# Cross-attention of a decoder block: where each quad's weighing of values stands among the scores on TensorE

## Chip, cores and metric

One core of a Trainium2 chip. The metric is device time of one launch in microseconds (us), the median of several runs; lower is better.

## What is computed

One pre-norm decoder block on x of 8 x 256 x 512 in float32. Three parts add to x in turn: causal self-attention with 16 heads of 32, cross-attention over a context, and a mixture of 16 experts (top 4) with two shared ones. The part that the change touches is the cross-attention. Cut to what matters, with b = 8 batches, 16 heads of 16 dimensions, and the 512 model dimensions taking the place of a sequence:

```python
q = rotary(Wq @ LN(x) + bq)          # per batch 256 x 512, 16 heads
k = rotary(Wk @ ctx + bk)
v = Wv @ ctx + bv
scores = einsum('bdhn,bdhm->bhnm', q, k) / sqrt(16)
prob = softmax(scores, axis=-1)
x2 = einsum('bhnm,bdhm->bdhn', prob, v)
x = x + Wm @ x2 + bm
```

## The kernel before, in words

The kernel is written engine by engine: each engine has its own list of instructions, run in order, and semaphores join the lists. `cross_attention` (L817) works as a software pipeline over the batches. `turns` (L895) calls `turn(t, ...)` for t = -2 to 8. Turn t attends to batch t (flag `attend`), finds the maxima of batch t + 1 (`maxima`), projects q and k of batch t + 2 (`projects`), normalises batch t + 3 (`pairs`) and makes the output projection of batch t - 1 (`ends`). So attention proper fills turns 0 to 7; turns 1 to 5 have every kind of work but for normalising, which stops after turn 4; turn 6 has no projections of q and k, turn 7 only attends and ends.

A turn has 16 **quads** (qd = 0 to 15). A quad stands for one quarter of the rows (kt = qd % 4) of one group of four heads (qd // 4). Its work for each of k = 0 to 3:

- `score` (L943, matmul L951): a 128 x 512 tile of scores of batch t + 1 into one of three PSUM banks `sc`. VectorE (DVE) takes its row maximum (`maximum`, L1044, instruction L1047). A score waits until the maximum three scores back is taken.
- `transposed_score` (L954, matmul L963): a transposed score tile of batch t for the quad after this one (qd + 1) into one of three banks `st`. It holds the maximum already as an additional row. ScalarE (ACT) takes the exponential into `pt` (`exponent`, L1188, instruction L1193). A transposed score waits until the exponential three back is done.
- The two use opposite halves of the array's rows and run side by side.

`weigh_values` (L966, matmul L976) then multiplies the four exponentials of a quad by the values: eight float32 matmuls in four column tiles into the one bank `pv`, summed over four quads (kt = 0 to 3). It waits for the quad's fourth exponential (L971), and at kt = 0 for VectorE to have emptied `pv` (`turned_out`, L973). VectorE does that in `turn_weighed` (L1054, L1056), behind the first maximum of quads 0, 4, 8 and 12; `invert`, `divide` and `turn_back` stand behind the second, third and fourth maximum of the same quad.

Other work is put between the quads. On TensorE, behind the scores of a quad: `project` in quads 0, 2, 6, 8 (six matmuls), `project_out` in quads 3 and 4 (twelve, L936), `turn_maxima` in quads 5, 7, 9, 13 (four small transposes, L927), `values` in quads 10, 11, 12, 14 (six of 256 columns, L921). Most of them share one bank, `proj`, in the fixed order USERS (L829): each waits until the one before it was copied out (`emptied`). The copies are `out` on ScalarE (L1166, L1170), in quads 1, 3, 7, 9 between its second and third exponential; `residual` on VectorE (L1079, L1081), in quads 4 and 5; `keep_values` (L1074) in quads 11, 12, 13, 15; `keep_maxima` on ScalarE (L1184). VectorE also makes `swap` (L1028, L1034) in quads 2, 4, 8 and 10 and `normalise` (L1010) in quad 11. GpSimd (POOL) rolls the projected tiles (L1246 to L1250) and makes the low part of the weighed result (L1258), which in quad 2 stands behind a roll in its queue and is what the first output projection waits for.

Before the change the call of `weigh_values(b, qd)` is the last of a quad, behind the projections.

Of the kernel before, what the change touches and what calls it, by code (L numbers as in the profile page):

```python
# [71 lines left out]
def split_product(nc, out, lhs, rhs, chunks, part=0, parts=1):  # L72

    total = chunks * len(PRODUCTS)
    last = None
    for m in range(part * total // parts, (part + 1) * total // parts):
        c, (a, b) = m // len(PRODUCTS), PRODUCTS[m % len(PRODUCTS)]
        last = nc.tensor.matmul(out, lhs(a, c), rhs(b, c), start=(m == 0), stop=(m == total - 1),  # L78
                                skip_group_check=parts > 1)
    return last  # L80
# [736 lines left out]
def cross_attention(nc, x_sb, moments, root_sems, identh, entry, ctx_dram, we_dram, we_pairs):  # L817
# [19 lines left out]
    with ExitStack() as ctx:  # L837
# [54 lines left out]
        def projected(u, e):  # L892
            return proj[:, :] if e or u == 0 else sc[:, u - 1, :]

        def turns(turn):  # L895

            for t in range(-2, B + 1):
                turn(t, 0 <= t < B, 0 <= t + 1 < B, 0 <= t + 2 < B, 0 <= t + 3 < B, 0 <= t - 1 < B)

        @block.tensor  # L900
        def _(pe):
            def free(what, b, k):

                n = before[what, b, k]
                if n:
                    pe.wait_ge(emptied, n)

            def project(u, e):

                side, oc = u // 2, u % 2  # L910
                if u == 0:
                    pe.wait_ge(x_low, 2 * e + 2)
                if u == 2:
                    pe.wait_ge(c_low, e + 1)
                if e:
                    free("project", e, u)
                split_product(nc, projected(u, e), lambda a, k: w[:, a, side, k, oc * P:(oc + 1) * P],
                              (lambda p, k: xn[:, p, k, :]) if side == 0 else (lambda p, k: cx[:, e % 2, p, k, :]),
                              CC).then_inc(filled, 1)

            def values(kt, c):  # L921

                free("values", c, kt)
                split_product(nc, proj[:, 0:CH], lambda a, k: cx[:, c % 2, a, k, kt * P:(kt + 1) * P],
                              lambda p, k: w[:, p, 2, k, :], CC).then_inc(filled, 1)

            def turn_maxima(g, c):  # L927

                pe.wait_ge(neg_ready, GROUPS * c + g + 1)
                free("maxima", c, g)  # L930
                mtp = proj[0:4, 0:G // 2].bitcast(F16)
                for t in range(4):
                    last = nc.tensor.transpose(mtp[:, t * P:(t + 1) * P], nm[:, g, t, :], identh[:, :])
                last.then_inc(filled, 1)

            def project_out(oc, b):  # L936

                pe.wait_ge(y_low, GROUPS * b + GROUPS)
                free("out", b, oc)
                split_product(nc, proj[:, :], lambda a, k: wm[:, a, k, oc * P:(oc + 1) * P],  # L940
                              lambda p, k: yt[:, p, k, :], GROUPS).then_inc(filled, 1)

            def score(c, qd, k):  # L943

                m, pair, qt = 4 * (QUADS * c + qd) + k, 2 * (qd // 4) + k // 2, qd % 4
                if qd == 0 and k == 0:
                    pe.wait_ge(stacked, 16 * 12 * (c + 1))
                if m >= RING:
                    pe.wait_ge(maxed, m - RING + 1)
                rows = slice(64 * (k % 2), 64 * (k % 2) + ROWS)  # L950
                nc.tensor.matmul(sc[:, m % RING, :], qs[rows, c % SLOTS, pair, qt * P:(qt + 1) * P],  # L951
                                 ks[rows, c % SLOTS, pair, :], start=True, stop=True).then_inc(score_done[k % 2], 1)

            def transposed_score(b, qd, k):  # L954

                m, pair, kt = 4 * (QUADS * b + qd) + k, 2 * (qd // 4) + k // 2, qd % 4
                if kt == 0 and k == 0:
                    pe.wait_ge(row_loaded[qd // 4], 32 * (b + 1))
                if m >= RING:
                    pe.wait_ge(exp_done, m - RING + 1)  # L960
                a = 1 - k % 2
                rows = slice(64 * a, 64 * a + ROWS + 1)
                nc.tensor.matmul(st[:, m % RING, :], ks[rows, b % SLOTS, pair, kt * P:(kt + 1) * P],  # L963
                                 qs[rows, b % SLOTS, pair, :], start=True, stop=True).then_inc(st_done[a], 1)

            def weigh_values(b, qd):  # L966

                hq, kt = qd // 4, qd % 4
                if qd == 0:
                    pe.wait_ge(emptied, before["values", b, 3] + 1)  # L970
                pe.wait_ge(exp_done, 4 * (QUADS * b + qd) + 4)  # L971
                if kt == 0 and GROUPS * b + hq:
                    pe.wait_ge(turned_out, GROUPS * b + hq)  # L973
                for j in range(4):
                    h = 2 * hq + j // 2 + PAIRS * (1 - j % 2)
                    last = nc.tensor.matmul(pv[j * 32:(j + 1) * 32, :], va[:, b % 2, kt, h, :],  # L976
                                            pt[:, (4 * qd + j) % 8, :], start=(kt == 0),
                                            stop=(kt == 3), skip_group_check=True, tile_position=(0, j * 32))
                last.then_inc(pv_done, 1)

            def turn(t, attend, maxima, projects, pairs, ends):
                b, c, e = t, t + 1, t + 2
                for qd in range(QUADS):
                    for k in range(4):
                        if attend and qd + 1 < QUADS:
                            transposed_score(b, qd + 1, k)
                        if maxima and qd + 1 == QUADS:
                            transposed_score(c, 0, k)
                        if maxima:
                            score(c, qd, k)  # L990
                    if projects and qd in (0, 2, 6, 8):
                        project((0, 2, 6, 8).index(qd), e)
                    if attend and qd == 7:
                        turn_maxima(3, b)
                    if ends and qd in (3, 4):
                        project_out(qd - 3, b - 1)
                    if maxima and qd in (5, 9, 13):
                        turn_maxima(qd // 4 - 1, c)
                    if maxima and qd in (10, 11, 12, 14):
                        values((10, 11, 12, 14).index(qd), c)  # L1000
                    if attend:
                        weigh_values(b, qd)
            turns(turn)

        @block.vector
# [1095 lines left out]
```

## Time and profile before

| | us |
|---|---|
| median of 3 runs | 1715.42 (1713.96 to 1721.19) |
| the profiled execution, its own time | 1717.24 |
| span of that execution, first to last instruction | 1715.5 |
| mean granted clock of TensorE | 0.928 of full |
| busy: TensorE, VectorE, ScalarE, GpSimd | 1460.0, 1044.3, 620.4, 692.6 |

The span is 1.7 us shorter than the execution's own time, which holds what lies around it. Times inside the trace are from the span's start. Cross-attention's attending turns run from 491 to 987 us of it. Busy times of engines overlap, so they don't add up to the span. In rows of the timeline, the bracket is how long the engine had been idle before the row, and who released it.

### The profile page before, as it was taken

How to read it: one execution, taken by the hardware profiler on the slowest of the kernel's cores; microseconds unless marked ns; L12 is line 12 of the kernel's file. 1: busy time of each engine (PE TensorE's matmuls, PEld its weight loads, DVE VectorE, ACT ScalarE, POOL GpSimd, SP SyncE). 2: the span in 40 equal slices, each digit the busy share in tenths (PEclk: the TensorE clock that was granted, in tenths of full speed). 3: DMA queues.
4: the chain of work that ended last, by engine and by line, in shares of the span. 5: the costliest groups of instructions: out<-in, count | busy, mean ns of one | idle time of the engine just before them, and what ended most of it. 6: DMA issues, size and time to landing. Idle time of an engine off the chain costs nothing. (4 is left out here: it accounts for less than half of the span.)

```text
span 1715.5 us, 28867 instructions
## 1 busy us (share of the span) xinstructions
PE 1460.0 (85%) x9520; PEld 691.3 (40%) x9521; DVE 1044.3 (61%) x1795; ACT 620.4 (36%) x1107; POOL 692.6 (40%) x696
## 2 busy tenths in 40 slices
PE   4689999882878888888888859998999999999987
PEld 2345455450212222222222235445555555556443
DVE  6446465656868778778788566433545445534576
ACT  4232323142257657665666754111111111111211
POOL 1101010025744534344330123656746465746474
PEclk9899999986579989998999968999999999999999
DMA  5954364605542113122120014457655656653465
GB/s 205 271 135 151 91 192 122 208 2 123 157 115 61 32 44 62 44 44 53 25 47 2 1 54 187 171 177 233 175 152 157 170 142 177 167 169 86 139 200 182
DMA packets 196727, 211.25 MB, mean 123 GB/s; under 512 B 89952, under 2 KB 162208, under 8 KB 196128
## 3 DMA queue, kind: packets, MB, share of 16 engines
q1 hardware_dynamic: 167840, 125.89, 27.6%
q0 software_dynamic: 18016, 64.76, 12.2%
q10 hardware_dynamic: 10784, 19.47, 3.1%
q8 instruction: 50, 0.82, 0.2%
q14 instruction: 37, 0.30, 0.1%
HBM read 101.09 MB, written 88.87 MB: 111 GB/s over the span
## 5 line engine op out<-in xcount | busy, mean ns | idle before, releaser
L1047 DVE TENSOR_REDUCE ca_mx<-ca_sc 128x1 f32<-128x512 f32 x512 | 325.7, 678 | 107.6 <-PE ca_sc L951 106.9
L1193 ACT ACTIVATE ca_pt<-ca_st 128x512 f32<-128x512 f32 x512 | 264.5, 595 | 113.1 <-PE ca_st L963 113.1
L78 PE MATMUL re_ab<-fx_w,fx_xt 128*128 x1800 | 296.1, 315 | 10.7 <-DMA fx_xt<-slot_rows 4.4
L951 PE MATMUL ca_sc<-ca_ks,ca_qs 48*128 48x512 f16 x512 | 188.5, 423 | 43.3 <-DMA ca_ks<-ca_scratch 25.0
L78 PEld LDWEIGHTS re_ab<-fx_w,fx_xt 128*128 128x128 f16 x1800 | 173.5, 98 | 109.0 <-issue 13.6
L963 PE MATMUL ca_st<-ca_qs,ca_ks 49*128 49x512 f16 x512 | 173.3, 398 | 48.9 <-ACT ca_pt L1193 41.7
L78 PE MATMUL re_yp<-fx_w,re_ht 128*128 (+1 forms) x666 | 156.0, 379 | 0.0
L976 PE MATMUL ca_pv<-ca_pt,ca_va 128*32 128x512 f32 x1024 | 144.0, 627 | 1.0 <-DVE ca_turned L1056 0.5
L963 PEld LDWEIGHTS ca_st<-ca_qs,ca_ks 49*128 49x128 f16 x512 | 42.4, 95 | 245.3 <-ACT ca_pt L1193 154.7
L78 PE MATMUL sh_ab<-fx_xn,sh_pair 128*128 (+3 forms) x576 | 129.2, 387 | 3.8 <-PEq L1729 3.4
L1882 ACT ACTIVATE re_gate<-re_ab 128x352 f32<-128x352 f32 x75 | 34.8, 464 | 244.4 <-PE re_ab L78 191.3
L756 POOL TENSOR_TENSOR sa_yt<-sa_yf,sa_yt 128x512 f16<-128x512 f32 x16 | 18.5, 1156 | 252.1 <-ACT sa_yt L690 252.1
L1909 DVE TENSOR_TENSOR re_hp<-re_hf,re_hp 128x352 f16<-128x352 f32 x75 | 78.4, 1045 | 42.2 <-ACT re_hp L1884 42.2
L1258 POOL TENSOR_TENSOR ca_yt<-ca_yf,ca_yt 128x512 f16<-128x512 f32 x32 | 37.0, 1157 | 163.3 <-ACT ca_yt L1182 163.3
L1907 DVE TENSOR_TENSOR re_hf<-re_ab,re_gate 128x352 f32<-128x352 f32 x75 | 39.4, 525 | 103.3 <-PE re_ab L78 103.3
L1246 POOL TENSOR_TENSOR ca_tf<-ca_tf,home 128x512 f32<-128x512 f32 x32 | 40.9, 1278 | 146.0 <-DVE ca_rf L1034 146.0
L1918 DVE COPY re_ht<-re_ht_ps 128x768 f16<-128x768 f16 x74 | 41.3, 558 | 93.7 <-PE re_ht_ps L1841 93.7
L1884 ACT ACTIVATE re_hp<-re_hf 128x352 f16<-128x352 f32 x75 | 37.2, 496 | 161.4 <-DVE re_hf L1907 161.4
L78 PE MATMUL sa_proj<-sa_xn,sa_w 128*128 128x512 f16 x384 | 90.6, 391 | 5.0 <-DVE home L579 3.9
L1950 POOL DMA_INDIRECT fx_rows<-slot_outs,fx_index x64 | 73.9, 1155 | 51.2 <-POOLq L1729 28.6
L78 PEld LDWEIGHTS re_yp<-fx_w,re_ht 128*128 128x128 f16 (+1 forms) x666 | 65.1, 98 | 68.9
L78 PEld LDWEIGHTS sh_ab<-fx_xn,sh_pair 128*128 128x128 f16 (+1 forms) x576 | 61.9, 108 | 69.9 <-issue 8.8
(252 smaller groups left out, 2453.1 us busy)
## 6 DMA issues: line engine op xcount, KB each, us to landing
slot_rows<-sa_zeros SPq DMA_DIRECT2D x12, 1792.0 KB, 15.5
slot_outs<-re_ys ACTq DMA_DIRECT2D x74, 256.0 KB, 2.1
fx_rows<-in_we POOLq DMA_DIRECT2D x28, 544.0 KB, 4.5
fx_first_raw<-in_we POOLq DMA_DIRECT2D x24, 544.0 KB, 4.4
sa_scratch<-home SPq DMA_DIRECT2D x16, 512.0 KB, 3.7
ca_scratch<-ca_qk SPq DMA_DIRECT2D x64, 128.0 KB, 1.8
sa_qs<-sa_scratch SPq DMA_DIRECT2D x12, 512.0 KB, 7.0
sa_ks<-sa_scratch SPq DMA_DIRECT2D x12, 512.0 KB, 7.0
```

What stands on the lines that cost most here:

```text
L78: last = nc.tensor.matmul(out, lhs(a, c), rhs(b, c), start=(m == 0), stop=(m == total - 1), skip_group_check=parts > 1)
L951: nc.tensor.matmul(sc[:, m % RING, :], qs[rows, c % SLOTS, pair, qt * P:(qt + 1) * P], ks[rows, c % SLOTS, pair, :], start=True, stop=True ...
L963: nc.tensor.matmul(st[:, m % RING, :], ks[rows, b % SLOTS, pair, kt * P:(kt + 1) * P], qs[rows, b % SLOTS, pair, :], start=True, stop=True ...
L976: last = nc.tensor.matmul(pv[j * 32:(j + 1) * 32, :], va[:, b % 2, kt, h, :], pt[:, (4 * qd + j) % 8, :], start=(kt == 0), stop=(kt == 3), ...
L1047: nc.vector.reduce_max(mx[:, qd // 4, qd % 4, 2 * a + jj:2 * a + jj + 1], sc[:, m % RING, :], AX.X).then_inc(maxed, 1)
L1193: nc.scalar.activation(pt[:, (4 * qd + k) % 8, :], st[:, m % RING, :], ACT.Exp, scale=SCALE).then_inc(exp_done, 1)
L1246: nc.gpsimd.tensor_tensor(tf[:, u, :], tf[:, u, :], freq[:, 0, :], ALU.mult).then_inc(rolled, 1)
L1884: nc.scalar.activation(hp[:, s, 0, :], hf[:, s, :], ACT.Copy).then_inc(h_high, 1)
L1907: nc.vector.tensor_tensor(hf[:, s, :], ab[:, s, 1, 0:I], gate[:, s, :], ALU.mult).then_inc(h_ready, 1)
L1909: nc.vector.tensor_tensor(hp[:, s, 1, :], hf[:, s, :], hp[:, s, 0, :], ALU.subtract).then_inc(h_low, 1)
L1918: nc.vector.tensor_copy(ht[:, s, :, :], ht_ps[:, 0:2 * IC, :]).then_inc(ht_ready, 1)
L1950: nc.gpsimd.indirect_dma_start(out=yg[:, m % RING, :], out_offset=None, in_=slot_outs, in_offset=bass.IndirectOffsetOnAxis(ap=route["index ...
```

## The change

The call moves, on TensorE's list alone. In a quad it now stands ahead of the third pair of scores (k == 2) rather than behind everything. No instruction, wait or buffer is added or taken away.

```diff
                 for qd in range(QUADS):
                     for k in range(4):
+                        if k == 2 and attend:
+                            weigh_values(b, qd)
                         if attend and qd + 1 < QUADS:
                             transposed_score(b, qd + 1, k)
...
                     if maxima and qd in (10, 11, 12, 14):
                         values((10, 11, 12, 14).index(qd), c)
-                    if attend:
-                        weigh_values(b, qd)
```

## Rows read from the trace of the kernel before

**Rows 1.** The page, part 1: busy time and share of each engine.

```profile
PE 1460.0 (85%) x9520; PEld 691.3 (40%) x9521; DVE 1044.3 (61%) x1795; ACT 620.4 (36%) x1107; POOL 692.6 (40%) x696
```

**Rows 2.** The page, part 5: groups: busy, mean ns, idle before, releaser.

```profile
L1047 DVE TENSOR_REDUCE ca_mx<-ca_sc 128x1 f32<-128x512 f32 x512 | 325.7, 678 | 107.6 <-PE ca_sc L951 106.9
L1193 ACT ACTIVATE ca_pt<-ca_st 128x512 f32<-128x512 f32 x512 | 264.5, 595 | 113.1 <-PE ca_st L963 113.1
```

**Rows 3.** Windows: us, PE, PEld, DVE, ACT, POOL busy, granted clock, DMA share, GB/s.

```profile
699.58:767.28 67.70, 56.37 (x345) 16.69 (x345) 55.09 (x104) 43.01 (x83) 28.93 (x23) 0.95 0.22 47
...
943.71:990.00 46.29, 36.11 (x220) 8.91 (x216) 24.56 (x53) 33.43 (x66) 4.62 (x4) 1.00 0.00 1
```

**Rows 4.** Waits of VectorE: windows 699.58 to 767.28, 699.58 to 719, 720.5 to 735, 735 to 755.

```profile
DVE ca_mx L1047 <- PE ca_sc L951: 12.6, 10, 4.2
...
DVE ca_mx L1047 <- PE ca_sc L951: 7.0, 3, 4.2
...
DVE ca_mx L1047 <- PE ca_sc L951: 1.8, 3, 0.8
...
DVE ca_mx L1047 <- PE ca_sc L951: 2.9, 3, 1.3
```

**Rows 5.** Timeline, quads 2 and 3 of turn 3: start us, us, engine.

```profile
693.77 0.72 DVE L1034 STREAM_SHUFFLE ca_rf<-ca_tf 128x512 f32<-128x512 f32 x1
...
699.58 2.76 PE L78 MATMUL ca_proj<-ca_yt,home 128*128 128x512 f16 x12 [1.26 <-POOL ca_yt L1258]
```

**Rows 6.** Timeline, from the end of quad 3 to the start of quad 5, turn 3.

```profile
702.27 1.07 PE L976 MATMUL ca_pv<-ca_pt,ca_va 128*32 128x512 f32 x8
...
703.27 0.39 PE L963 MATMUL ca_st<-ca_qs,ca_ks 49*128 49x512 f16 x1
...
703.73 0.69 DVE L1047 TENSOR_REDUCE ca_mx<-ca_sc 128x1 f32<-128x512 f32 x1 [4.18 <-PE ca_sc L951]
704.33 0.71 DVE L1056 STREAM_TRANSPOSE ca_turned<-ca_pv 128x512 f32<-128x512 f32 x1
...
705.64 0.73 DVE L1081 SCALAR_TENSOR_TENSOR x_sb<-ca_proj,home,x_sb 128x512 f32<-128x512 f32 x1
...
706.52 2.75 PE L78 MATMUL ca_proj<-ca_yt,home 128*128 128x512 f16 x12 [1.66 <-DVE x_sb L1081]
...
710.66 0.69 DVE L1047 TENSOR_REDUCE ca_mx<-ca_sc 128x1 f32<-128x512 f32 x1 [0.84 <-PE ca_sc L951]
```

**Rows 7.** Timeline, quads 6 and 7 of turn 3, behind a projection.

```profile
716.89 1.07 PE L976 MATMUL ca_pv<-ca_pt,ca_va 128*32 128x512 f32 x8
...
718.23 0.39 PE L963 MATMUL ca_st<-ca_qs,ca_ks 49*128 49x512 f16 x1
...
718.35 2.52 DVE L1047 TENSOR_REDUCE ca_mx<-ca_sc 128x1 f32<-128x512 f32 x4 [2.03 <-PE ca_sc L951]
```

**Rows 8.** Timeline, a plain quad of turn 7 (no maxima there).

```profile
946.23 0.60 PE L963 MATMUL ca_st<-ca_qs,ca_ks 49*128 49x512 f16 x3
946.65 2.07 ACT L1193 ACTIVATE ca_pt<-ca_st 128x512 f32<-128x512 f32 x4 [0.46 <-PE ca_st L963]
947.30 0.39 PE L963 MATMUL ca_st<-ca_qs,ca_ks 49*128 49x512 f16 x1 [0.47 <-ACT ca_pt L1193]
947.62 1.06 PE L976 MATMUL ca_pv<-ca_pt,ca_va 128*32 128x512 f32 x8
```

**Rows 9.** Timeline, quad 4 of turn 0: a weighing that waits for VectorE.

```profile
502.03 0.71 DVE L1056 STREAM_TRANSPOSE ca_turned<-ca_pv 128x512 f32<-128x512 f32 x1
...
502.88 1.07 PE L976 MATMUL ca_pv<-ca_pt,ca_va 128*32 128x512 f32 x8 [0.33 <-DVE ca_turned L1056]
```

**Rows 10.** Timeline, quads 11 and 12 of turn 3.

```profile
735.78 2.44 DVE L1010 TENSOR_SCALAR ca_norm<-x_sb,home 128x512 f32<-128x512 f32 x2
...
741.92 1.94 PE L976 MATMUL ca_pv<-ca_pt,ca_va 128*32 128x512 f32 x8
```

**Rows 11.** Windows, TensorE alone, quad 12 of turn 3: busy, clock, DMA.

```profile
741.00:744.00 3.00, 3.00 (x15) 0.50 0.87 138
```

## The prediction

> **What bounds the kernel now.** The page's busy shares come first [rows 1]: TensorE leads with 85%, but that is a mean over three stages, so I go on to the groups. There the three engines of the cross-attention wait for each other [rows 2]: VectorE's maxima sat idle 107 us for scores and ScalarE's exponentials 113 us for transposed scores. Then one period of turn 3, from its first output projection to the next turn's, by windows [rows 3]: 67.7 us, with VectorE busy 55.1, TensorE 56.4 and ScalarE 43.0. None is full. VectorE's list is the tightest: its only waits are for scores, 12.6 us in ten pieces [rows 4], and 55.1 + 12.6 = 67.7. So in turns 0 to 6 the change is worth what it does to these waits. In turn 7 there are no maxima; VectorE is busy 24.6 of 46.3 us [rows 3] and the loop TensorE - ScalarE sets the pace. The time outside these turns stays as it is.
>
> Five durations carry the rest. **a)** Weighing to next score 1.00 us (702.27 to 703.27) [rows 6]; score to weighing 0.32 (947.30 to 947.62) [rows 8]; score to score about 0.23 (three in 0.60, the last 0.39 long shows 0.1 to 0.23; I take the larger). **b)** Transposed score to its exponential 0.42 (946.23 to 946.65), exponentials 0.50 apart (four in 2.07, one 0.57 long), exponential's start to the score that it releases 0.65 (946.65 to 947.30) [rows 8]. **c)** Score to its maximum 0.46 (703.27 to 703.73) and maxima 0.6 apart (703.73 to 704.33) [rows 6]. **d)** Start of the transpose that empties `pv` to the weighing 0.85 [rows 9]. **e)** Start of the residual to the next output projection 0.88 (705.64 to 706.52) [rows 6].
>
> **The change, part by part.** The same eight matmuls of 128 quads are moved; nothing is added on any queue, no DMA is moved or passed. The weighing wants the quad's fourth exponential, and the transposed score behind it (k = 2) wants that same one, so on that semaphore nothing new is waited for. What changes is what stands in its shadow.
>
> *Behind an output projection (quads 3 and 4, turns 1 to 7).* Now TensorE waits 1.26 us for GpSimd, projects 2.69, weighs 1.00, and VectorE gets a score after 4.18 us [rows 5, 6]. After the change the weighing of quad 3 is done ahead of the wait: scores 1.00 earlier. In quad 4 it is to wait for the transpose of `pv`: maximum at 702.73, transpose 703.34, weighing 704.19 (d), third score 705.19, fourth 705.42, projection at 705.65; it could start at 705.52 by (e). So the weighing also slips into a stall, the 1.66 before 706.52 [rows 6], and quad 5 begins at 708.35 and not 710.20. VectorE's waits there: 4.18 becomes 3.18, and the next, 0.84 [rows 6], becomes about 0: gain 1.85 per turn. (The row will show some 2.3, as quad 3's own third score comes 0.9 later and its queue ends later; that is no gain.)
>
> *Behind a projection of q or k (quads 0, 2, 6, 8).* Here ScalarE has its copy between two exponentials, and it can only start when the projection is over: the second score waits for copy, exponential and release, 1.34 in all (716.89 to 718.23) [rows 7]. The weighing lies in that shadow now. Moved, the first score comes 1.00 earlier, but the second still waits until 1.34; the weighing then waits for the fourth exponential (+0.50), and the third score comes at 1.34 + 0.50 + 1.00 = 2.84 rather than about 1.83. VectorE waits 0.65 (first), 0.74 (second) and 0.9 (third) in quad 7, and about 0.4 + 0.9 in quads 9 and 1, where now it waits at the first score alone, 2.03 in quad 7 [rows 7] and 0.8 in quad 8, the longest of its row [rows 4]. Quads 6 to 9: now 2.03 + 0.8 = 2.8, then 0.7 (quad 6, ahead of whose third score the queue is empty) + 0.65 + 1.64 (quad 7) + 0.24 (quad 8) + 1.3 (quad 9) = 4.5. Quads 0 and 1: now 0, then 0.85, as the weighing of quad 0 waits for the transpose, + 1.3. Loss 1.7 + 2.2 = 3.9.
>
> *Behind the values (quads 10, 11, 12, 14).* The gap ahead of the next first score loses the weighing's 1.00. Waits now: 1.8 - 0.8 = 1.0 in quads 10 and 11, and 2.9 in quads 12 to 15 [rows 4], 3.9; each is 1.3 or shorter, so nearly all go. What comes up is the third score of quads 10 and 14, whose second waits for a small copy on ScalarE, 0.46 and 0.45: 0.9. Gain 3.0, if the clock stays up.
>
> *Sum of a full turn at full clock*: -1.85 + 3.9 - 3.0 = -1.0. By rows that is 7.0 + 1.8 + 2.9 = 11.7 of waits before [rows 4] and 10.7 after. The tenth wait, 0.8 in quad 3, doesn't count: it lies behind the swap at 693.77, whose chain through GpSimd sets the output projection at 699.58 [rows 5], and that chain is not changed.
>
> *The clock.* In quads 11 and 12 VectorE normalises for 2.44 us, TensorE stands still, and its granted clock then falls to 0.50, that is 1.2 GHz; a weighing takes 1.94 [rows 10, 11]. With the weighing of quad 12 now waiting for the transpose behind those 2.44 us, TensorE is idle for some 4 us there in one piece (734.4 to 738.65). If the slow stretch then covers the weighing, the third score, the values and quad 13, VectorE pays up to 3.4 more than at full clock, so +2.4 per turn; if it is over early, -1.0. Both ends are as near, I take the middle, +0.7.
>
> *Plain quads of turn 7.* Before, a quad is 1.07 + 0.32 + 1.00 = 2.39 [rows 8]. After, the loop runs third score, exponential 0.42, the next 0.50, release 0.65, weighing 1.00: 2.57. Twelve such are +2.2; the last weighing can't hide behind its exponentials, +1.2; quads 4 and 5, behind the output projections, win back 1.7. Turn 7: +1.7.
>
> *Borders.* A score to a full-height matmul takes 0.32, to another score 0.23 (a). The change makes one such border more in every quad with other work; where the weighing is released by an exponential or a transpose it costs nothing, which leaves quads 5, 11 and 13: 3 x 0.09 x 7 = 2 us at most, 1 taken. The Trainium skill ("TensorE: Matmul & The Clock Gate", Part 3, What overlaps and what doesn't) says that a weight load overlaps matmuls in flight only when its row group differs. By it every added border would cost a load that is not overlapped, and this change adds some 14 a turn; what isn't hidden stays within those 2 us.
>
> *Total.* Turn 0 has no output projection, so it lacks the gain of 1.85: 0.7 + 1.85 = +2.5. Turns 1 to 4: 4 x 0.7 = +2.8. Turn 5, without normalising: -1.0. Turn 6, without projections of q and k, walked in the same way: -1.6. Turn 7 +1.7, borders +1. Sum +5.4 on the profiled execution's own 1717.24, so 1722.6. That execution lies 1.8 above the median of the runs shown, so I state 1721.
>
> **The rivals.** What a measurement of this kernel can tell from no change is about 0.5%, 8.6 us.
>
> *A, a weighing fewer in every long gap.* The change's plain effect: VectorE starves behind projections, and each gap is 1.00 shorter. If VectorE has enough queued scores to ride over the later second and third one behind a projection of q or k (three queued last 1.8 us, the third comes 1.5 after the second), the 3.9 lost above vanishes in the six turns that have such projections and part of the weighing's shadow in turn 6 too: some 7 x 3.9 = 27 less, 1694. For it: every wait of VectorE stands at a first score, and weighings alone never starve it. Against it: the 1.34 shadow, in which the weighing is free already.
>
> *B, the late third score.* From the point at which VectorE has fewer than three scores waiting when the weighing begins, each weighing in the middle starves it by 0.9 (0.32 + 1.00 + 0.46, less 0.9 of maxima). I have that in about six quads. With ten a turn it is 4 x 0.9 = 3.6 more in seven turns, 25: 1746. For it: the loop of 2.57 against VectorE's 2.45 for four maxima, so that its queue runs empty in plain quads. Against: in quads 11 to 13 and 15 VectorE has added work and lags.
>
> *C, no effect at all*, since both places want the same exponential: within 1 us, 1715.
>
> **How the numbers follow.** Likeliest, gains and losses cancel: 0.45, from 1712 (full clock in turns 0 to 4, five times 1.7 less) to 1729 (slow in all five). A: 0.27. B: 0.25. C: 0.03. The likeliest reaches beyond 8.6 us below or above in a small part, and A and B may come out half as large as priced. So faster 0.28 (A, and little else), same 0.40 (most of the likeliest, and C), slower 0.32 (B, and the likeliest above 1724). The range 1698 to 1737 takes in most of A's spread and half of B's.
>
> **What would show it.** Right: the wait before quad 4's first maximum falls from 4.2 to some 2.3; behind projections in quads 7, 9 and 1 VectorE shows new waits of 0.4 to 0.9 at the second and third score; the second output projection's 1.66 stall is gone; L976 gets waits for the exponential and, at quads 0, 8 and 12, for the transpose of some 1 to 4 us; plain quads of turn 7 take 2.57. Wrong: VectorE's total wait in a period far from 12, or slow-clock stretches elsewhere than in quad 12.

## The result, and the profile after

The changed kernel takes 1736.35 us (median of 10 runs, 1725.63 to 1748.32) against 1713.76 us for the kernel before on the same chip (median of 10, 1711.86 to 1721.19). The ratio is 1.0127, 95% interval 1.0094 to 1.0160: 22.6 us slower. The profiled execution took 1736.41 us, with a span of 1734.7 us and a mean granted clock of 0.927 (0.928 before). Its spread is wider than that of the kernel before, and follows the granted clock: 0.933 in the run of 1725.63 us, 0.921 in the one of 1748.32.

So the range (1698 to 1737) held the time with 0.65 us to spare, and the forecast of 1721 was 15 us too low. "Slower by over 0.5%", to which I gave 0.32, is what came. That the range held is luck in part: two terms of the sum did not come and nearly cancelled, and two causes of the loss were priced too low or at nothing.

The page's busy shares, part 1, and three groups of part 5, to be read beside [rows 1, 2]:

```profile
PE 1450.3 (84%) x9520; PEld 677.7 (39%) x9521; DVE 1062.1 (61%) x1795; ACT 624.1 (36%) x1107; POOL 690.8 (40%) x696
...
L1047 DVE TENSOR_REDUCE ca_mx<-ca_sc 128x1 f32<-128x512 f32 x512 | 330.6, 682 | 112.3 <-PE ca_sc L951 110.6
...
L1193 ACT ACTIVATE ca_pt<-ca_st 128x512 f32<-128x512 f32 x512 | 270.1, 593 | 100.0 <-PE ca_st L963 100.0
...
L976 PE MATMUL ca_pv<-ca_pt,ca_va 128*32 128x512 f32 x1024 | 147.3, 648 | 51.0 <-DVE ca_turned L1056 39.3
```

The last of these groups in the kernel before:

```profile
L976 PE MATMUL ca_pv<-ca_pt,ca_va 128*32 128x512 f32 x1024 | 144.0, 627 | 1.0 <-DVE ca_turned L1056 0.5
```

The same numbers of instructions ran. VectorE's wait for scores is hardly changed (107.6 to 112.3) and ScalarE's is smaller (113.1 to 100.0). New is the last row: TensorE now stands 51.0 us ahead of a weighing, 39.3 of them for the transpose that empties `pv`. Before, the same wait was 0.5 us in all.

The waits between 490 and 1010 us, and those between the first residuals of turns 3 and 4 (total, times, longest):

```profile
PE ca_pv L976 <- DVE ca_turned L1056: 39.3, 20, 3.8
...
DVE ca_mx L1047 <- PE ca_sc L951: 11.9, 16, 2.2
...
PE ca_pv L976 <- DVE ca_turned L1056: 7.7, 4, 3.8
```

VectorE's 12.6 us in ten pieces [rows 4] have become 11.9 in sixteen: more, shorter ones, as walked. TensorE's 7.7 is all new.

Windows of the changed kernel, each from one turn's first residual (L1081) to the next one's: turns 3, 4 and 6, and from that of turn 7 to the last residual (us, then busy time of PE, PEld, DVE, ACT, POOL, clock, DMA share, GB/s):

```profile
710.79:779.26 68.47, 53.08 (x350) 14.52 (x344) 56.45 (x105) 43.33 (x83) 28.83 (x23) 0.98 0.22 47
779.26:852.88 73.62, 58.22 (x350) 15.19 (x344) 56.73 (x105) 43.52 (x83) 28.83 (x23) 0.88 0.19 37
914.85:975.25 60.40, 52.07 (x302) 13.07 (x302) 39.35 (x74) 36.40 (x70) 4.63 (x4) 0.86 0.00 1
975.25:1019.77 44.52, 33.00 (x180) 8.26 (x178) 21.93 (x47) 25.48 (x49) 4.63 (x4) 0.92 0.00 1
```

The same four stretches of the kernel before:

```profile
705.64:773.34 67.70, 56.37 (x344) 16.69 (x344) 55.09 (x105) 43.01 (x85) 28.93 (x23) 0.95 0.22 48
773.34:842.21 68.87, 57.76 (x344) 16.77 (x344) 55.14 (x106) 43.01 (x85) 28.91 (x23) 0.93 0.19 39
902.48:956.95 54.47, 45.31 (x299) 13.09 (x299) 38.91 (x74) 35.66 (x71) 4.63 (x4) 1.00 0.00 1
956.95:999.66 42.71, 32.27 (x177) 8.66 (x177) 21.88 (x48) 24.61 (x49) 4.62 (x4) 0.96 0.00 1
```

Turn 3 costs 0.8 more although its clock is higher (0.98 against 0.95). Turn 4 costs 4.75 more and turn 6 5.9 more; both at a lower clock, turn 6 at 0.86 where it had run at 1.00. Here is the sum of the prediction beside the trace, read from the start of each turn's first residual (568.87, 842.21, 902.48, 956.95 and the last at 999.66 before; 572.90, 852.88, 914.85, 975.25 and 1019.77 after):

| term | forecast | trace |
|---|---|---|
| turn 0, to the first residual | +2.5 | +4.0 |
| turns 1 to 4 | +2.8 | +6.6 |
| turn 5 | -1.0 | +1.7 |
| turn 6 | -1.6 | +5.9 |
| turn 7 | +1.7 | +1.8 |
| borders | +1 | within the others |
| sum | +5.4 | +20.1 |

VectorE's list is what bounds these turns, so its own time is read too. From the first residual of turn 1 to that of turn 6 (us). The last two kernels of the table come with the experiments below: in one only quads 0, 8 and 12 are moved, in the other all are and the bank is emptied early.

| kernel | length | VectorE busy | its waits for scores | TensorE's waits for the bank |
|---|---|---|---|---|
| before | 333.61 | 271.35 | 61.9 | 0 |
| changed | 341.95 | 279.60 | 61.2 | 30.0 |
| quads 0, 8, 12 alone | 346.70 | 275.93 | 70.3 | 27.1 |
| bank emptied early | 318.73 | 270.87 | 47.6 | 2.2 |

In these five turns the changed kernel is 8.3 us longer. VectorE's waits for scores did not grow; its busy time did, by 8.25. Part of this is how busy time is counted: a maximum behind a wait shows 0.69 where one in a row adds 0.6, and there are 80 waits where there were 46. Part is longer instructions, of which more below.

Now the walk, place by place. First quads 3 to 5 of turn 3, to be read beside [rows 6] (the timeline: start, us, engine, in brackets the idle time and who ended it):

```profile
708.86 0.69 DVE L1047 TENSOR_REDUCE ca_mx<-ca_sc 128x1 f32<-128x512 f32 x1 [2.18 <-PE ca_sc L951]
709.47 0.71 DVE L1056 STREAM_TRANSPOSE ca_turned<-ca_pv 128x512 f32<-128x512 f32 x1
...
710.32 1.07 PE L976 MATMUL ca_pv<-ca_pt,ca_va 128*32 128x512 f32 x8 [1.31 <-DVE ca_turned L1056]
...
711.86 1.47 PE L78 MATMUL ca_proj<-ca_yt,home 128*128 128x512 f16 x6
```

The wait of 4.18 us is 2.18 (forecast 2.3), transpose to weighing is 0.85 as in [rows 9], and the second output projection starts without its stall of 1.66.

Then quad 7, behind a projection, beside [rows 7]:

```profile
722.04 0.69 DVE L1047 TENSOR_REDUCE ca_mx<-ca_sc 128x1 f32<-128x512 f32 x1 [0.65 <-PE ca_sc L951]
...
723.38 0.69 DVE L1047 TENSOR_REDUCE ca_mx<-ca_sc 128x1 f32<-128x512 f32 x1 [0.64 <-PE ca_sc L951]
724.86 1.89 DVE L1047 TENSOR_REDUCE ca_mx<-ca_sc 128x1 f32<-128x512 f32 x3 [0.79 <-PE ca_sc L951]
```

One wait of 2.03 has become three, 0.65, 0.64 and 0.79, where the walk had 0.65, 0.74 and 0.9: in sum 2.08.

Quad 12, the weighing behind the normalising, beside [rows 10]:

```profile
741.33 2.71 DVE L1010 TENSOR_SCALAR ca_norm<-x_sb,home 128x512 f32<-128x512 f32 x2
...
743.95 0.68 DVE L1047 TENSOR_REDUCE ca_mx<-ca_sc 128x1 f32<-128x512 f32 x1
744.55 0.70 DVE L1056 STREAM_TRANSPOSE ca_turned<-ca_pv 128x512 f32<-128x512 f32 x1
745.40 1.88 PE L976 MATMUL ca_pv<-ca_pt,ca_va 128*32 128x512 f32 x8 [3.83 <-DVE ca_turned L1056]
...
747.88 0.69 DVE L1047 TENSOR_REDUCE ca_mx<-ca_sc 128x1 f32<-128x512 f32 x1 [1.49 <-PE ca_sc L951]
```

The two rows of the kernel before for the exponential and the maximum behind quad 12's weighing:

```profile
744.43 1.08 ACT L1193 ACTIVATE ca_pt<-ca_st 128x512 f32<-128x512 f32 x2 [5.03 <-PE ca_st L963]
...
744.46 0.69 DVE L1047 TENSOR_REDUCE ca_mx<-ca_sc 128x1 f32<-128x512 f32 x1 [1.15 <-PE ca_sc L951]
```

TensorE of the changed kernel there, first the idle stretch and then what follows it (us, PE busy, clock, DMA share, GB/s), to be read beside [rows 11]:

```profile
742.00:745.40 3.40, 0.00 (x1) 1.00 0.22 77
745.40:750.00 4.60, 4.60 (x26) 0.63 0.84 146
```

TensorE waits 3.83 us with its next work queued behind the weighing. When it starts again the granted clock has fallen, the weighing takes 1.88 instead of 1.07, and VectorE waits 1.49 for the score behind it. But the kernel before was hardly better off here: its weighing of quad 12 took 1.94 [rows 10], VectorE waited 1.15 behind it, and ScalarE stood 5.03 us for its next transposed score where it now stands 5.19.

A plain quad of turn 7, beside [rows 8]:

```profile
988.25 1.07 PE L976 MATMUL ca_pv<-ca_pt,ca_va 128*32 128x512 f32 x8
...
990.81 1.06 PE L976 MATMUL ca_pv<-ca_pt,ca_va 128*32 128x512 f32 x8
```

From weighing to weighing 2.56 us (988.25 to 990.81, and the next at 993.37), where 2.57 was forecast.

Last, turn 6 on TensorE alone, in two windows up to its last 1.25 us:

```profile
914.85:960.00 45.15, 37.82 (x253) 0.96 0.01 1
960.00:974.00 14.00, 13.00 (x43) 0.52 0.00 0
```

Its loss is one stretch of some 14 us at 0.52, that is at about 1.2 GHz, which the kernel before did not have (1.00 over the whole turn).

### The profile page after: what moved, and what is told of

Same layout as the page of the kernel before. It is cut to its first block and busy times, and to the rows that moved or that the text cites. A ratio compares the mean times of both kernels' runs of the same rounds, so it can differ in the third digit from the quotient of the medians.

```text
span 1734.7 us, 28867 instructions
## 1 busy us (share of the span) xinstructions
PE 1450.3 (84%) x9520; PEld 677.7 (39%) x9521; DVE 1062.1 (61%) x1795; ACT 624.1 (36%) x1107; POOL 690.8 (40%) x696
## 3 DMA queue, kind: packets, MB, share of 16 engines
q1 hardware_dynamic: 167840, 125.89, 27.1%
## 5 line engine op out<-in xcount | busy, mean ns | idle before, releaser
L1047 DVE TENSOR_REDUCE ca_mx<-ca_sc 128x1 f32<-128x512 f32 x512 | 330.6, 682 | 112.3 <-PE ca_sc L951 110.6
L1193 ACT ACTIVATE ca_pt<-ca_st 128x512 f32<-128x512 f32 x512 | 270.1, 593 | 100.0 <-PE ca_st L963 100.0
L963 PE MATMUL ca_st<-ca_qs,ca_ks 49*128 49x512 f16 x512 | 170.9, 404 | 61.9 <-ACT ca_pt L1193 53.6
L951 PE MATMUL ca_sc<-ca_ks,ca_qs 48*128 48x512 f16 x512 | 179.1, 421 | 35.0 <-DMA ca_ks<-ca_scratch 26.3
L976 PE MATMUL ca_pv<-ca_pt,ca_va 128*32 128x512 f32 x1024 | 147.3, 648 | 51.0 <-DVE ca_turned L1056 39.3
L963 PEld LDWEIGHTS ca_st<-ca_qs,ca_ks 49*128 49x128 f16 x512 | 35.3, 95 | 241.1 <-ACT ca_pt L1193 182.4
L1909 DVE TENSOR_TENSOR re_hp<-re_hf,re_hp 128x352 f16<-128x352 f32 x75 | 84.1, 1121 | 42.2 <-ACT re_hp L1884 42.2
L78 PEld LDWEIGHTS re_yp<-fx_w,re_ht 128*128 128x128 f16 (+1 forms) x666 | 65.1, 98 | 68.9
L78 PEld LDWEIGHTS sh_ab<-fx_xn,sh_pair 128*128 128x128 f16 (+1 forms) x576 | 61.9, 108 | 69.6 <-issue 8.4
```

The lines of the kernel that those rows point to most:

```text
L1047: nc.vector.reduce_max(mx[:, qd // 4, qd % 4, 2 * a + jj:2 * a + jj + 1], sc[:, m % RING, :], AX.X).then_inc(maxed, 1)
L1193: nc.scalar.activation(pt[:, (4 * qd + k) % 8, :], st[:, m % RING, :], ACT.Exp, scale=SCALE).then_inc(exp_done, 1)
L1909: nc.vector.tensor_tensor(hp[:, s, 1, :], hf[:, s, :], hp[:, s, 0, :], ALU.subtract).then_inc(h_low, 1)
```

## The experiments

All twelve were timed in five rounds beside the kernel before. Each of the first four moves the weighing in some quads only and leaves it in its old place in the others; together they make the change. The skeleton is the same for all subsets (line numbers behind it shift by two, so L1056 reads L1058):

```diff
+                        if k == 2 and attend and COND:
+                            weigh_values(b, qd)
...
-                    if attend:
+                    if attend and not (COND):
                         weigh_values(b, qd)
```

### Around the output projections: `COND` is `qd in (3, 4)`

> The weighing is in the middle in quads 3 and 4 alone, at the end in the other 14. Theory (gains behind output projections, losses elsewhere): TensorE idles there anyway, first for GpSimd (1.26 us) and then for the residual (1.66 us), and both weighings slip into these stalls; 1.85 us less in each of 7 turns, 13 us less than before, ratio 0.992. Rival (the late third score costs wherever the weighing stands in the middle): no gain, 0 to 6 us more.

1701.89 us against 1713.94, ratio 0.9925 [0.9907, 0.9942]: 12.0 us faster. The timeline of TensorE in quads 4 and 5 of turn 3:

```profile
697.69 1.06 PE L976 MATMUL ca_pv<-ca_pt,ca_va 128*32 128x512 f32 x8 [1.31 <-DVE ca_turned L1058]
...
699.23 2.76 PE L78 MATMUL ca_proj<-ca_yt,home 128*128 128x512 f16 x12
```

The weighing waits 1.31 for the transpose, in what had been the stall of 1.66 ahead of the projection, which is gone. Seven turns at 1.85 are 13. The term holds, alone and within its interval. (The two traces differ by more, 2.7 in turn 3, where this kernel also had the higher clock, 0.97 against 0.95.)

### The first quads of three groups: `COND` is `qd in (0, 8, 12)`

> In the middle in quads 0, 8 and 12 alone, those that open a group of four, where the weighing waits for VectorE to empty the bank. Theory: TensorE stands still for 1.3 us in quad 0, 0.7 in quad 8 and up to 3.8 in quad 12 while later scores could have gone, so VectorE starves at their third score; 1 to 2 us per turn, and the clock falls in quad 12: 7 to 15 us more than before. Rival (the wait for the bank is covered by VectorE's own queue, and the loss lies behind the projections of q and k): within 3 us of before.

1735.27 against 1713.94, ratio 1.0124 [1.0104, 1.0145]: 21.3 us slower, as much as the whole change. Both theories had it smaller. Its mean clock is 0.937, above that of the kernel before. All waits between 490 and 1010 us for the transpose, and quad 12 of turn 3:

```profile
PE ca_pv L976 <- DVE ca_turned L1058: 35.8, 22, 3.1
```

```profile
747.02 1.06 PE L976 MATMUL ca_pv<-ca_pt,ca_va 128*32 128x512 f32 x8 [3.09 <-DVE ca_turned L1058]
```

The weighing behind this wait still runs at full clock (1.06), and the 3.6 us of TensorE's work behind it at half:

```profile
748.02:751.60 3.58, 3.58 (x20) 0.52 0.84 138
```

The first residuals of turns 1 to 7 lie 1.6, 4.5, 6.2, 9.8, 11.9, 14.7 and 17.2 us behind those of the kernel before, and the last residual 18.9. Turns 5 and 6 tell the wait from the clock and from the normalising, which stops after turn 4: both kernels had a granted clock of 1.00 in them, and this one still takes 2.7 us more in turn 5 and 2.5 more in turn 6. So it is not mainly the clock. The wait costs about half of each microsecond that TensorE stands (18.9 us for 35.8).

Turn 5 also shows how. VectorE has three new waits, all at a third score right behind such a weighing: 0.15 in quad 8, 0.40 in quad 12 and 0.79 in quad 0. The walk had 0.24 in quad 8 and 0.85 in quad 0. The rest is VectorE's own time, 52.30 us busy against 50.90, for which the walk had nothing: its multiply in quad 8 (L1066 here, L1064 before) takes 1.36 instead of 0.44. It starts 0.19 us behind an instruction of GpSimd's rolls (L1249), where before it started 0.12 ahead of the same instruction (L1247).

### Behind the projections of q and k: `COND` is `qd in (1, 2, 6, 7, 9)`

> In the middle in the quads around the projections of q and k that open no group. Theory: the weighing leaves the shadow of ScalarE's copy (1.34 us behind the projection) and delays the third score by 1.0; 2 to 3 us per turn in turns 0 to 5, some 12 to 18 us more than before, ratio about 1.009. Rival (no part of the loss is here, it is the wait for the bank and the clock): within 3 us of before.

1727.30 against 1713.94, ratio 1.0073 [1.0057, 1.0089]: 13.4 us slower. The number lies where the theory had it, and its reason does not. The first residuals of turns 1 to 7 stand at +0.0, -1.5, -1.0, -0.3, -0.8, +0.7 and +1.5 against the kernel before: at the start of turn 7, behind six turns with the loss of 3.9 that I had walked, nearly nothing is lost. Nearly all comes in turn 7, which has no such projections, though the weighing is moved in the same five quads there. From its first residual to the third, in this kernel and in the kernel before:

```profile
958.45:1005.29 46.84, 37.99 (x165) 7.78 (x165) 21.13 (x46) 24.83 (x49) 4.62 (x4) 0.71 0.00 1
```

```profile
956.95:995.97 39.02, 29.52 (x165) 7.56 (x165) 21.13 (x46) 24.61 (x49) 4.62 (x4) 0.96 0.00 1
```

The same work takes 7.8 us more at a granted clock of 0.71: a stretch of some 28 us (977 to about 1005) ran at half clock. By its last residual this trace is 9.3 behind.

### The other quads: `COND` is `qd in (5, 10, 11, 13, 14, 15)`

> In the middle in the remaining six quads, those with the values and two with the transposes of maxima. Theory: the gaps behind the values lose the weighing's 1.0 us; 2 to 3 us less per turn, 10 to 20 us less than before, less what turn 7 loses (0.2 per quad). Rival (the late third score costs as much as the shorter gap gives): within 4 us of before. If the four sets act alone, their four differences add up to the change's own +22 us.

1718.50 against 1713.94, ratio 1.0031 [1.0011, 1.0051]: 4.6 us slower. The gain of 3.0 a turn behind the values did not come. The first residuals of turns 1 to 7 stand at +0.9, +1.2, +1.9, +2.4, +1.8, +3.7 and +1.9. Turn 3 has a slow stretch at quad 6 that it did not have (the projection there takes 2.74, VectorE's wait behind it is 3.32 instead of 2.03), and three waits of 0.30, 0.19 and 0.78 in place of two of 0.41 and 1.33. VectorE's waits in quads 10 to 15 fell from 3.9 to 2.6, where nearly all of them were to go, and the slow stretch took the 1.3 back at the wait behind it. In turn 5 the granted clock was 0.92 where it had been 1.00.

The four subsets give -12.0 + 21.3 + 13.4 + 4.6 = +27.3 against +22.6 for the change. With intervals of about 3 us on each subset and nearly 6 on the change, they add up in time. They need not in cause: the half-clock stretch of turn 7 that makes up most of the third subset's loss is not in the trace of the change.

### The bank emptied early

To take the wait away and keep the weighing in the middle, the change is kept whole and VectorE's transpose moves too: to the end of the quad whose weighing closes the group, ahead of the normalising.

```diff
-                    if weighed:
-                        turn_weighed(hq, of)
...
+                    if attend and qd % 4 == 3:
+                        turn_weighed(qd // 4, b)
```

> The changed kernel (weighing in the middle in all quads), but VectorE empties the bank of the weighed result at the end of the fourth quad of a group, ahead of its normalising, and not behind the first maximum of the next. Theory (the wait for the bank is the largest loss): the waits of the weighings for VectorE, 38 us in the changed kernel, go nearly to 0; 14 to 24 us less than the changed kernel, so 0 to 8 above the kernel before. Rival (the late third score, or the clock, costs in every quad): the waits go, but the time stays within 5 us of the changed kernel's +22.

1701.45 against 1715.21, ratio 0.9933 [0.9909, 0.9957]: 13.8 us faster than before. Compared through the kernel before, that is 22.6 + 13.8 = 36 us faster than the change, well beyond the 14 to 24 of the theory. The wait between 490 and 1010 us, quads 11 and 12 of turn 3, and a whole period (first residual of turn 4 to that of turn 5):

```profile
PE ca_pv L976 <- DVE ca_turned L1056: 2.8, 5, 0.6
```

```profile
724.23 0.70 DVE L1056 STREAM_TRANSPOSE ca_turned<-ca_pv 128x512 f32<-128x512 f32 x1
724.86 2.09 DVE L1010 TENSOR_SCALAR ca_norm<-x_sb,home 128x512 f32<-128x512 f32 x2
...
725.08 1.06 PE L976 MATMUL ca_pv<-ca_pt,ca_va 128*32 128x512 f32 x8 [0.61 <-ACT ca_pt L1193]
```

```profile
759.35:824.23 64.88, 53.83 (x348) 14.65 (x344) 54.76 (x106) 43.40 (x83) 29.15 (x23) 0.97 0.20 42
```

The transpose stands ahead of the normalising, so quad 12's weighing waits 0.61 for its exponential instead of 3.83 for the transpose. 39.3 us of waits are 2.8, and the period of turn 4 is 64.9 us where it had been 68.9 before and 73.6 after. So the wait costs when it is added alone (the subset above) and its removal gains. But the two do not give one price. Without the second subset's 21.3, the other three would leave +6.0, and this kernel stands at -13.8. By the table of the five turns, 13.6 of the 23.2 us by which it beats the change are shorter waits of VectorE and 8.7 its own shorter busy time. The clock has a share too: its runs go from 1695.59 at a mean clock of 0.942 to 1709.49 at 0.930. No run parts these from the wait.

### The change in turn 7 alone, and in turns 0 to 5 alone

`COND` is `b == 7`:

> The weighing is in the middle only in turn 7, which has no maxima; turns 0 to 6 are those of before. Theory by the walk at full clock: 1.7 us more. Rival (the longer plain quads leave TensorE idle often enough for its clock to fall in this turn, as it did behind quads 1, 2, 6, 7 and 9 moved alone): 5 to 10 us more, with a stretch at half clock between 960 and 1000 us that the kernel before has not.

1718.62 against 1715.21, ratio 1.0027 [1.0014, 1.0041]: +3.4 us, between the two. `COND` is `b < 6`:

> In the middle in turns 0 to 5, at the end in turns 6 and 7. Theory: the six turns with projections carry 10 to 14 of the +22 us (the first output projections of the traces stand 12.4 us later at turn 6); the rest is turn 6 and 7. Rival (the loss is one per quad, everywhere alike): six of eight turns, +16 to +18.

1731.32 against 1715.21, ratio 1.0086 [1.0068, 1.0104]: +16.1, the rival's number. What is left for turn 6 is 22.6 - 16.1 - 3.4 = 3.1, with an interval wider than the number, as that of the change alone is nearly 6 either way. Most of the loss is made in turns 0 to 5, the ones with projections of q and k.

### Output projections and values together: `COND` is `qd in (3, 4, 5, 10, 11, 13, 14, 15)`

> In the middle in quads 3, 4, 5, 10, 11, 13, 14, 15, the first and the fourth set together. If the sets act alone: -12.0 + 4.6 = 7.4 us less than before. If the two sets share a cause (VectorE's queue, or where the clock falls), the sum is missed by more than 4 us: between 0 and -3 less where quad 5 and its neighbours undo the gain, or down to -16 where an earlier score in quad 5 lets the values' gaps close.

1706.63 against 1715.21, ratio 0.9945 [0.9926, 0.9964]: -8.6, where adding the two subsets gives -12.0 + 4.6 = -7.4. The two sets act alone, and moving the values' quads gains nothing even when quad 4 is mended too.

### Early emptying with the weighing in its old place

The kernel before with the edit on `turn_weighed` alone.

> The kernel before (weighing at the end of the quad) with the early emptying of the bank alone. Theory (the early emptying only helps because the weighing in the middle waits for it): before the change that wait is 0.5 us in all, so nothing is to be won, and VectorE now has to wait itself for the weighing of quads 3, 7, 11 and 15 behind the projections; 5 to 20 us more than before. Rival (emptying the bank early is a gain in itself, and the place of the weighing doesn't matter): 10 us or more less than before.

1712.85 against 1716.58, ratio 0.9983 [0.9965, 1.0002]: -3.7, which the interval doesn't tell from nothing. Neither expectation came. The early emptying is worth nothing that this can measure by itself; with the weighing in the middle it is worth some 36.

### Early emptying, the weighing in the middle in turns 0 to 6 only

Turn 7 was the one place where the middle was forecast and measured as a loss, so it keeps the old place there (`COND` is `b < 7`, with the early emptying).

> Early emptying, weighing in the middle in turns 0 to 6, at the end in turn 7. Theory: turn 7 alone cost 3.4, and has no maxima for which an earlier score would count; 3 us less than with the early emptying in all turns, 16 to 18 less than before. Rival (turn 7's cost was the clock's phase): the same 13.8 less, give or take 3.

1698.31 against 1716.58, ratio 0.9897 [0.9879, 0.9916]: 18.3 us faster than before, the fastest version of this study. Its interval touches that of the kernel with all turns moved, so the step from 13.8 is not certain; in the traces turn 7 takes 42.71 us instead of 44.29.

### The same without quads 1, 2, 6 and 9

If the third score behind a projection of q or k were late at a price of 3.9 a turn, taking those quads back should help.

> Early emptying, weighing in the middle but for quads 1, 2, 6 and 9, the ones around the projections of q and k. Theory of the prediction (in those quads the weighing leaves the shadow of ScalarE's copy): 5 to 12 us less than with all quads in the middle, 19 to 26 less than before. Rival (that loss was only one of the clock in turn 7, as the traces say, where quads 1, 2, 6, 7 and 9 moved alone reached turn 7 within 1.5 us of before): the same 13.8 less, give or take 4.

1707.03 against 1716.58, ratio 0.9940 [0.9923, 0.9956]: -9.6. With the early emptying and all quads moved it was -13.8. Taking the quads back lost some 4 us, so once the bank is free the middle is not a loss in them. The intervals touch (0.9909 to 0.9957 against 0.9923 to 0.9956), so the size is open; the 5 to 12 us of gain that the prediction's loss of 3.9 a turn asked for are excluded.

### Behind the scores, ahead of the projection

The weighing stands behind the quad's loop over k, so behind all its four scores, but ahead of its projection, with the kernel before's emptying.

```diff
...
+                    if attend:
+                        weigh_values(b, qd)
                     if projects and qd in (0, 2, 6, 8):
...
-                    if attend:
-                        weigh_values(b, qd)
```

> Weighing behind all four pairs of scores, but ahead of the projection of its quad; the bank is emptied where it was. Theory: the third score is not delayed, the wait for the bank falls to about 1 us in quads 0 and 8, and the weighings of quads 3 and 4 slip into the stalls for GpSimd and the residual: 5 to 12 us less than before. Rival (what counts is a gap of the weighing and the projection together, wherever the weighing stands next to it): within 3 us of before.

1765.26 against 1716.58, ratio 1.0284 [1.0269, 1.0298]: 48.7 us slower, on the other side of both. The waits between 490 and 960 us:

```profile
DVE ca_mx L1047 <- PE ca_sc L951: 117.6, 128, 3.9
...
PE ca_st L963 <- ACT ca_pt L1193: 72.4, 119, 0.9
ACT ca_tf L1170 <- PE ca_proj L78: 68.9, 24, 4.7
ACT ca_mt L1186 <- PE ca_proj L933: 46.7, 27, 4.5
```

The same four of the kernel before:

```profile
DVE ca_mx L1047 <- PE ca_sc L951: 83.4, 65, 5.8
...
ACT ca_tf L1170 <- PE ca_proj L78: 37.4, 24, 2.7
...
PE ca_st L963 <- ACT ca_pt L1193: 29.2, 76, 0.6
...
ACT ca_mt L1186 <- PE ca_proj L933: 22.6, 28, 2.3
```

ScalarE's two copies of a projected or turned tile wait 115.6 us instead of 60.0, and behind them TensorE's next transposed score (72.4 for 29.2) and VectorE's maxima (117.6 for 83.4). These 51 waits are 55.6 us longer in all, 1.1 us each, about the weighing's own 1.00: behind a projection it runs while ScalarE copies, ahead of it it delays the copy and what stands behind the copy. So the shadow in which the prediction saw the weighing is there. The kernel moves all quads at once, so how much of the 48.7 is made behind which projection is not shown. TensorE's waits for the bank are only 5.9 us here, so this loss is another one.

## Why the prediction was right and wrong

**What bounds the turns.** That VectorE's waits for scores were the whole slack of a period held: after, 56.45 busy and 11.9 of waits make 68.35 of 68.47. But I took VectorE's busy time as fixed, and this is one of the two steps that failed. It rose from 55.09 to 56.45 in that turn, more than the whole difference of 0.8, and by 8.25 us over turns 1 to 5, as much as these turns lost (8.3). The waits came near to the walk in sum: for turn 5, where no clock term stands, it had -1.0, and VectorE's waits there went from 9.3 to 8.6; its busy time rose by 2.1 and made the turn 1.7 longer. The multiply of the weighed result and the normalising take longer. Two groups of the kernel before, between 490 and 1000 us (busy, mean ns of one, idle before):

```profile
L1064 DVE TENSOR_TENSOR ca_quot<-ca_turned,ca_rden 128x256 f32<-128x256 f32 x32 | 16.3, 510 | 0.2
L1010 DVE TENSOR_SCALAR ca_norm<-x_sb,home 128x512 f32<-128x512 f32 x10 | 12.2, 1254 | 0.0
```

and of the changed kernel:

```profile
L1064 DVE TENSOR_TENSOR ca_quot<-ca_turned,ca_rden 128x256 f32<-128x256 f32 x31 | 22.1, 712 | 0.1
...
L1010 DVE TENSOR_SCALAR ca_norm<-x_sb,home 128x512 f32<-128x512 f32 x10 | 13.6, 1394 | 0.0
```

That is 7 us over the attention, in a place where the change adds no instruction. With the bank emptied early they are 517 and 1081 ns. In the one pair of rows told above, the longer multiply starts behind an instruction of GpSimd and the shorter one ahead of it; that this is the cause in general was only argued, no run isolated it.

**Behind an output projection** (-1.85 a turn): right in mechanism and size, 12.0 us alone where 13 were forecast, with each of its signs in the trace.

**The wait for the bank: the other step that failed, in its size.** The prediction saw that the weighing of quads 0, 8 and 12 would wait for the transpose, and priced it as 0.85 in quad 0, 0.24 in quad 8 and a clock term in quad 12, 1.7 a turn on average in the turns that normalise. Measured alone it costs 21.3 us, 2.7 a turn over eight turns, and without it the changed kernel wins 13.8 instead of losing 22.6. The cost is about as large in turns 5 and 6 as in the others, at full clock and without the normalising, so the clock term stood for a loss of another kind. In turn 5 the waits at the third scores of quads 8 and 0 came as priced (0.15 for 0.24, 0.79 for 0.85). What the walk lacked there is the third score of quad 12 (0.40) and VectorE's longer own time (1.4). Whether the queues of scores and exponentials, run down while TensorE stands, cost more further on was argued and is not shown: ScalarE's stand at quad 12 is 5.19 us where it was 5.03.

**The clock** (taken in the middle between -1.0 and +2.4 a turn): the sign was right, the place only partly. In turn 3 the stretch was where it was forecast, at quad 12, with the mean clock of the turn even higher than before; VectorE's wait behind that weighing was 1.49, where it had been 1.15. In turn 4 (0.93 to 0.88, +4.75) and in turn 6 (1.00 to 0.86, +5.9, forecast -1.6 with full clock) it was more. That the clock would hold in turn 6 was taken from the kernel before and nothing supported it for the kernel after. The subset of quads 1, 2, 6, 7 and 9 shows the same at its plainest: 7.8 of the 9.3 us that its trace loses fall in one piece of turn 7 at 0.71.

**Behind a projection of q or k** (+3.9 a turn): the waits at the second and third score came within 0.1 of their sizes, and still the loss was not there: +1.5 us in seven turns in the trace of that subset, and taking four of these quads back with the bank emptied early did not help. The walk added new waits and kept the later ones. In quads 6 to 9 of turn 3 of that subset the waits are 0.55, 0.65, 0.64, 0.79 and 0.34, together 2.97, where there were 2.83 before and the walk had 4.5: those behind quad 7 shrank or went.

**Behind the values** (-3.0 a turn): did not come, by two kernels (+4.6 alone, -8.6 with the output projections). The gap of 1.33 went and smaller ones came in its place, so that 1.3 of the 3.0 was won in turn 3, and a slow-clock stretch took it. Here too the walk ended at the next wait.

These two errors had opposite signs and nearly equal sizes, so that the sum of a full turn (-1.0) looked sound while two of its three terms were not, and VectorE's longer busy time was missing from it.

**Turn 7**: 2.56 us a plain quad (2.57), +1.8 in the trace (+1.7); alone, by the medians, +3.4. **Borders**: the last score ahead of quad 11's weighing starts at 738.35 and the weighing at 738.66 with its first weight load, 0.31 for the 0.32 of [rows 8]. The Trainium skill ("TensorE: Matmul & The Clock Gate", Part 3, What overlaps and what doesn't) has it that a load overlaps only where its row group differs. The trace does not decide it here: this load starts with its first matmul and not earlier, but the profile has it waiting for an exponential as well. No run isolates what the borders cost in time, so the 1 us taken is neither shown nor refuted.

**The rivals.** B (1746, late third scores) was nearest in time to 1736, but not by its mechanism: it asked for 3.6 us more of waits a turn, and VectorE's waits over turns 1 to 5 went from 61.9 to 61.2. Late third scores do cost where the weighing before them has waited for the bank. A (1694, every long gap one weighing shorter) fell as a forecast for this change; it is close to what the version with the early bank does (1698 to 1701). So a gain was there, and the wait for the bank, which I had not made a rival, covered it; that it is A's gain was not shown. No case of mine said that TensorE's wait is the main loss.

**Still open.** Why the slow-clock stretches fall in turns 4 and 6 of the change and in turn 7 of one subset was not settled: the granted clock can be read, but no run moved the stretches alone. Runs of the same changed kernel differ by up to 22.7 us with a mean clock from 0.921 to 0.933, so part of the 22.6 is how often they fall. It is not all: the changed kernel's two runs at 0.933 take 1725.63 and 1729.27 us, and the seven at 0.933 of the kernel before, beside the experiments on three chips, 1711.54 to 1715.34. Also open is why the early emptying wins 36 us against the change when the wait alone costs 21.

## What to carry to other kernels

When an operation is moved forward in one engine's list, list every semaphore that it waits for in each of its positions, and move what signals them too: the early emptying alone was worth nothing, the earlier weighing alone cost 22.6 us, both together won 13.8, and 18.3 with turn 7 left as it was. A walk that ends at the next wait adds waits that come with others that go: follow it on until the queues are back where they were. And where one engine's list bounds a period, its busy time is a term of the sum like its waits: here its waits over turns 1 to 5 changed by -0.7 us where +1.8 was forecast, and its busy time by +8.25 where nothing was. Try a move in subsets of its places before all at once, since the same step won 12.0 us around the output projections and lost 21.3 in the quads that open a group. The subsets' times added up here within their intervals, and still the sum without one of them missed by 20 us what came when its wait was taken away.

## What was not expected of the hardware

One unchanged program has a range of mean granted clocks from run to run, and its time follows: 1725.63 us at 0.933 and 1748.32 at 0.921 for the changed kernel, about 1.9 us for each 0.001 between these two. The idle piece of TensorE at quad 12 is followed by a lower clock, and not always at once: behind 3.83 us of waiting the changed kernel's weighing took 1.88 in turn 3, while behind 3.09 us in the subset with quads 0, 8 and 12 it took 1.06 in turn 3, with the clock down 1 us later (0.52 over 3.6 us), and 1.94 in turn 1. And a multiply of 128 x 256 on VectorE has a mean of 510 ns in one order of the work and of 712 in another.
